# Corner tables of a deformable convolution written row by row by the stages ahead of it

## The edit

The table gets a guard of zeros at both ends and its rows are ordered as the slots are (partition, then slot). Both tables are written straight from SBUF, one row of six slots at a time, in six transfers. The LayerNorm, the pointwise product and the offsets of layer 2 move into the mixture of layer 1 (`PointwiseNext`), two chunks behind the experts; the LayerNorm of layer 3 moves into the mixture of layer 2 (`TableNext`). All loops over chunks of the mixture, in all three layers, are written out instead of looped. `l2a` is gone, `l3a` keeps the halo and the offset convolution, and the corner stage gets more index arithmetic and a wait for the table.

```diff
+def write_table_row(sp, table, x, i, sem):
+    at = lambda p, row, j, r, c: (LEAD + p * S + row * BX + j) * CORNERS * C + (2 * r + c) * C
+    own = x[:, i * BX:(i + 1) * BX]
+    for r, row, p in ((0, i, 0), (1, i - 1, 0) if i else (1, BY - 1, -NX)):
+        pairs = bass.AP(tensor=own.tensor, offset=own.offset, ap=[own.ap[0], [C, BX - 1], [1, 2 * C]])
+        put = lambda where, dims: bass.AP(tensor=table.tensor, offset=table.offset + where, ap=[[S * CORNERS * C, P]] + dims)
+        sp.dma_start(put(at(p, row, 0, r, 0), [[CORNERS * C, BX - 1], [1, 2 * C]]), pairs).then_inc(sem, 16)
+        sp.dma_start(put(at(p, row, BX - 1, r, 0), [[1, C]]), own[:, BX - 1]).then_inc(sem, 16)
+        sp.dma_start(put(at(p - 1, row, BX - 1, r, 1), [[1, C]]), own[:, 0]).then_inc(sem, 16)
...
+class NormOfChunks:
...
+    def centre(self, dve, c):
+        link = chain(dve, self.steps, 3 * c)
+        x = self.x[:, self.chunk(c)]
+        link(dve.tensor_reduce(self.total[:], x, AX, ALU.add))
+        link(dve.tensor_scalar(self.total[:], self.total[:], -1.0 / C, None, ALU.mult))
+        dve.tensor_tensor(self.out[:, self.chunk(c)], x, self.over(self.total[:]), ALU.add).then_inc(self.centred, 1)
+    def squares(self, act, c):
...
+        act.activation(self.square[:], self.out[:, self.chunk(c)], ACT.Square).then_inc(self.squared, 1)
+    def variance(self, dve, c):
+        dve.wait_ge(self.squared, c + 1)
+        dve.tensor_reduce(self.var, self.square[:], AX, ALU.add).then_inc(self.steps, 1)
+        dve.wait_ge(self.steps, 3 * c + 3)
+        return dve.tensor_scalar(self.var, self.var, 1.0 / C, 1e-6, ALU.mult, ALU.add)
...
+class PointwiseNext:
...
+    def pool(self, pool, c):
+        pool.wait_ge(self.var_ready, c + 1)
+        pool.tensor_tensor(self.rstd[:], self.var[:], self.minus_half[:, 0:CH], ALU.pow).then_inc(self.rstd_ready, 1)
+    def turn(self, pe, m):
+        pe.wait_ge(self.norm.ready, m // 2 + 1)
+        pe.wait_ge(self.copied, m) if m else pe.wait_ge(self.taps_ready, 1)
+        for k in range(self.HALF):
+            mm = pe.transpose(self.ps_t[0:C, k * P:(k + 1) * P], self.xn[:, m * self.HALF + k], self.ident[:])
+        mm.then_inc(self.turned, 1)
+    def project(self, pe, m):
+        pe.wait_ge(self.copied, m + 1)
+        if m:
+            pe.wait_ge(self.points, m)
+        for k in range(self.HALF):
+            mm = pe.matmul(self.ps_o[:, k], self.xt[m % 2][:, k], self.both[:], start=True, stop=True)
+        mm.then_inc(self.made, 1)
+    def copy_points(self, act, m):
+        act.wait_ge(self.made, m + 1)
+        at = slice(m * self.HALF, (m + 1) * self.HALF)
+        act.activation(self.xp[:, at], self.ps_o[:, :, 0:C], ACT.Copy)
+        act.activation(self.off[:, at], self.ps_o[:, :, C:C + 2 * K2], ACT.Copy).then_inc(self.points, 1)
+    def sync(self, sp):
+        sp.wait_ge(self.cleared, 16 * 2 * len(self.tables))
+        for i in range(BY):
+            sp.wait_ge(self.points, -(-(i + 1) * BX // self.HALF))
+            write_table_row(sp, self.table, self.xp, i, self.written)
...
 def mixture_ffn(...):
-        NH_BUF = 2 if sampling else 4
+        NH_BUF = 2 if sampling or points else 4
             def root(c):
                 pool.wait_ge(s["var"], c + 1)
-                pool.tensor_tensor(rstd[:], var[:], minus_half[:], ALU.pow).then_inc(s["rstd"], 1)
+                if following:
+                    pool.tensor_tensor(both_rstd[:], both_var[:], minus_half[:], ALU.pow).then_inc(s["rstd"], 1)
+                else:
+                    pool.tensor_tensor(rstd, var, minus_half[:, 0:CH], ALU.pow).then_inc(s["rstd"], 1)
...
             def chunk(i, sample, last_chunk=False):        # VectorE
+                if following and i:
+                    dve.wait_ge(s["added"], 2 * i)
+                    following.norm.centre(dve, i - 1)
                 if sampling and not last_chunk:
                     norm(i + NORM_AHEAD, False)
+                elif following:
+                    follow(i - 1)
                 combine(i, sample, last_chunk)
...
-            if sampling:
-                with dve.Fori(0, sampled_chunks) as i:
-                    chunk(i, True)
-            with dve.Fori(sampled_chunks, NCH - 1) as i:
-                chunk(i, False)
-            chunk(NCH - 1, False, True)
+            for i in range(NCH):
+                chunk(i, i < sampled_chunks, i == NCH - 1)
...
 def corner_points(...):
-            if corner_table:
-                corner_table.sync(sp)
+            sp.wait_ge(table_written, 16 * ROW_WRITES * BY)
...
-            link(dve.scalar_tensor_tensor(out=over[:], in0=corner[0][:], scalar=float(W), in1=corner[1][:], op0=ALU.mult, op1=ALU.add))
-            link(dve.tensor_scalar(index[:], over[:], image_base[:, 0:1], None, ALU.add))
+            flat = base_y
+            link(dve.scalar_tensor_tensor(out=flat[:], in0=corner[0][:], scalar=float(BX), in1=corner[1][:], op0=ALU.mult, op1=ALU.add))
+            for a, (cells, jump) in enumerate(((BY, NX * S - BY * BX), (BX, S - BX))):
+                c = corner[a][:]
+                link(dve.tensor_scalar(whole[:], c, 1.0 / cells, None, ALU.mult))
+                link(dve.scalar_tensor_tensor(out=over[:], in0=whole[:], scalar=float(cells), in1=c, op0=ALU.mult, op1=ALU.is_gt))
+                link(dve.tensor_tensor(over[:], whole[:], over[:], ALU.subtract))
+                link(dve.scalar_tensor_tensor(out=flat[:], in0=over[:], scalar=float(jump), in1=flat[:], op0=ALU.mult, op1=ALU.add))
+            link(dve.tensor_scalar(index[:], flat[:], image_base[:, 0:1], None, ALU.add))
```

More of the change, by code:

```diff
@@ L632, with __init__, sync @@
+class TableNext:
+    def __init__(self, st, X, xn, table, table_written, var, rstd):
+        self.xn, self.table, self.written = xn, table, table_written
+        self.norm = NormOfChunks(st, X, xn, var, rstd)
+    def sync(self, sp):
+        for i in range(BY):
+            sp.wait_ge(self.norm.ready, -(-(i + 1) * BX // CH))
+            write_table_row(sp, self.table, self.xn, i, self.written)
 E_N, HID = 8, 128
@@ L658, in mixture_ffn @@
         square = st.sb("square", [P, CH, C])
-        total, var, rstd, minus_half = (st.sb(n, [P, CH]) for n in ("total", "var", "rstd", "minus_half"))
+        total = st.sb("total", [P, CH])
+        both_var, both_rstd, minus_half = (st.sb(n, [P, 2 * CH]) for n in ("var", "rstd", "minus_half"))
+        var, rstd = both_var[:, 0:CH], both_rstd[:, 0:CH]
         xt = st.sb("xt", [P, CT])
@@ L727, in _ @@
                     root(c)
-            with pool.Fori(sampled_chunks, NCH - 1) as i:
-                root(i + NORM_AHEAD)
+            for i in range(sampled_chunks, NCH):
+                if i + NORM_AHEAD < NCH:
+                    root(i + NORM_AHEAD)
+                if points and i:
+                    points.pool(pool, i - 1)
+            if points:
+                points.pool(pool, NCH - 1)
+            if following:
+                for c in range(NCH, NCH + 2):
+                    root(c)
         @block.vector
@@ L734, in _ @@
             over = lambda t: t[:].unsqueeze(2).to_broadcast([P, CH, E_N])
+            norm_count = lambda c: NORM_STEPS + (1 if following and c >= 2 else 0)
             def norm_steps(c, first_pass):
-                link = chain(dve, s["norm"], c * NORM_STEPS)
-                x = X[:, bass.ds(c * CH, CH), :]
+                link = chain(dve, s["norm"], sum(norm_count(n) for n in range(c)))
+                x = X[:, c * CH:(c + 1) * CH, :]
                 def mean():
@@ L757, in scale @@
                     dve.wait_ge(s["rstd"], c + 1)
-                    link(dve.tensor_tensor(xn[:], xn[:], rstd[:].unsqueeze(2).to_broadcast([P, CH, C]), ALU.mult))
+                    link(dve.tensor_tensor(xn[:], xn[:], rstd.unsqueeze(2).to_broadcast([P, CH, C]), ALU.mult))
+                    if following and c >= 2:
+                        following.norm.scale(dve, c - 2)
                 def split_parts():
@@ L850, in _ @@
             if sampling:
-                with dve.Fori(0, AHEAD) as c:
+                for c in range(AHEAD):
                     for k in range(CH):
@@ L903, in _ @@
                 pe.sem_inc(sampling.sum_read, 1)
-                with pe.Fori(0, AHEAD * ROUNDS) as r:
+                for r in range(AHEAD * ROUNDS):
                     for n in range(NBUF):
@@ L943, in chunk @@
                 for k in range(CH):
-                    down(i, k)
                     half = 1 - k // SLOTS
[L946 to L949, removed]
+                    if not points:
+                        down(i, k)
+                    if half or not last_chunk:
+                        for e in HIDDEN_AT[k % SLOTS]:
+                            up(i if half else i + 1, half, e)
+                    if points:
+                        down(i, k)
+                        if i >= 2 and k in (0, 3):
+                            points.turn(pe, 2 * (i - 2) + k // 3)
```

(77 more changed lines are left out.)

315 lines of the change are left out of this document (166 added, 149 removed).

## The computation

```python
# layer 1, second half, and layer 2, second half: mixture of 8 experts on every token
x = x + mixture(layernorm(x))                 # top 2 of 8, 64 -> 128 -> 64, gelu

# layer 2, first half: deformable depthwise convolution
h  = layernorm(x) @ pw_w.T                    # pointwise product
of = h @ off_w.T + off_b                      # 2 * 9 offsets per token
# nine points per token: bilinear from the four corners of h around each point
x  = x + sum_k dw_w[:, k] * bilinear(h, place + tap_k + of_k)

# layer 3, first half: modulated deformable convolution (DCNv2)
n  = layernorm(x)
of = conv3x3(n, w_off) + b_off                # 18 offsets and 9 masks per token
x  = x + sum_k w_dcn[:, :, k] @ (mask_k * bilinear(n, place + tap_k + of_k))
```

## The kernel as it stood

| | us |
|---|---|
| median of three runs | 3961.67 (3956.61 to 3966.16) |
| profiled execution: time, span | 3953.09, 3951.3 |
| PE, DVE, POOL, ACT busy | 2420.4, 2337.0, 1690.9, 825.9 |
| `l1f` | 1340 to 1604 |
| `l2a` | 1604 to 1674 |
| `l2c` | 1674 to 1818 |
| `l2f` | 1818 to 2729 |
| `l3a` | 2729 to 2930 |
| `l3c` | 2930 to 2963 |
| `l3g` and the selection | from 2963 |

### Its profile

One profiled execution on the slowest core, in us unless ns is written; L12 is line 12 of the kernel. 1 busy time (PEld: TensorE's weight loads), 2 busy tenths in 40 slices (PEclk: granted clock), 3 DMA queues, 4 the chain that ended last, 5 costly groups with the idle time before them and its releaser, 6 DMA issues. The chain is left out here.

```text
span 3951.3 us, 38335 instructions
## 1 busy us (share of the span) xinstructions
PE 2420.4 (61%) x13640; PEld 1866.5 (47%) x13640; DVE 2337.0 (59%) x2861; ACT 825.9 (21%) x1310; POOL 1690.9 (43%) x1501
## 2 busy tenths in 40 slices
PE   3868996961777899602667777776642454444451
PEld 2768995960333689501244444445212443334341
DVE  5983886121999488522456666667025666666656
ACT  2242542011332255210011111112110111111110
POOL 2000002001888100104777777762007777777730
PEclk7986997985898899755778888887875555555555
DMA  1000000014000000144333333330433333333321
GB/s 27 1 1 10 0 0 10 1 29 48 0 0 0 9 0 0 33 86 105 105 94 103 102 102 102 102 93 7 80 75 114 102 102 102 102 101 100 102 64 25
DMA packets 95353, 221.30 MB, mean 56 GB/s; under 512 B 35212, under 2 KB 47140, under 8 KB 94485
## 3 DMA queue, kind: packets, MB, share of 16 engines
q0 software_dynamic: 62208, 169.95, 14.9%
q1 hardware_dynamic: 33045, 50.05, 6.8%
HBM read 190.95 MB, written 28.96 MB: 56 GB/s over the span
## 5 line engine op out<-in xcount | busy, mean ns | idle before, releaser
L1683 POOL DMA_INDIRECT l3g_rows<-l_table,l_index x648 | 627.3, 968 | 196.9 <-issue 195.3
L1683 POOL DMA_INDIRECT l2f_rows<-l_table,l_index x648 | 620.5, 958 | 197.3 <-issue 194.3
L1733 PE MATMUL l2f_ps_sampled<-l2f_rows,ident 128*128 128x512 f32 (+1 forms) x1152 | 376.8, 485 | 243.0 <-DVE l2f_rows L1701 178.4
L1349 POOL TENSOR_TENSOR l1w_point<-l1w_hat_x,l1w_hat_a 128x1296 f32<-128x1296 f32 x100 | 291.6, 2956 | 348.9 <-ACT l1w_hat_x L1310 234.5
L1733 PEld LDWEIGHTS l2f_ps_sampled<-l2f_rows,ident 128*128 128x128 f32 x1152 | 199.3, 209 | 419.0 <-DVE l2f_rows L1701 247.7
L1394 PE MATMUL l1w_ps_acc<-l1w_part,ident 128*128 128x384 f32 x600 | 236.4, 542 | 198.0 <-DVE l1w_part L1369 198.0
L1707 DVE TENSOR_REDUCE l3g_sampled<-l3g_rows 128x576 f32<-128x2304 f32 x72 | 293.3, 4074 | 2.5
L1394 PEld LDWEIGHTS l1w_ps_acc<-l1w_part,ident 128*128 128x128 f32 x600 | 118.2, 209 | 316.1 <-DVE l1w_part L1369 220.7
L1701 DVE TENSOR_TENSOR l2f_rows<-l2f_rows,l2f_ps_near_weight 128x2304 f32<-128x2304 f32 x72 | 183.5, 2548 | 110.2 <-DMA l2f_rows<-l_table,l_index 109.6
L2110 PE MATMUL l3g_ps_turn<-ident,l3g_sampled 128*128 128x128 f32 (+1 forms) x360 | 93.0, 422 | 234.7 <-DVE l3g_sampled L1707 234.7
L2118 PE MATMUL l3g_ps_out<-l_taps_w,l3g_sampled_t 128*128 128x64 f32 (+1 forms) x720 | 182.4, 424 | 61.2 <-ACT l3g_sampled_t L2156 61.2
(11 more groups left out here) (527 smaller groups left out, 5157.2 us busy)
## 6 DMA issues: line engine op xcount, KB each, us to landing
l2f_rows<-l_table,l_index POOLq DMA_INDIRECT x648
l3g_rows<-l_table,l_index POOLq DMA_INDIRECT x648
l_table<-l2c_table_rows SPq DMA_DIRECT2D x64, 144.0 KB
l_table<-l3a_table_rows SPq DMA_DIRECT2D x64, 144.0 KB
l1w_v_halo<-v_image SPq DMA_DIRECT2D x16, 320.0 KB
l2c_table_halo<-l_image SPq DMA_DIRECT2D x16, 182.0 KB
l3a_table_halo<-l_image SPq DMA_DIRECT2D x16, 182.0 KB
load_x_channels<-in_x SPq DMA_DIRECT2D x4, 576.0 KB
```

The costliest lines, as they stand in the source:

```text
L1349: pool.tensor_tensor(point[n % 2][:], hat_x[e][:], hat_a[(q * N + d) % 2][:], ALU.mult).then_inc(s["point"], 1)
L1683: pool.indirect_dma_start(out=self.rows[s % NBUF][:, k], out_offset=None, in_=self.table, in_offset=bass.IndirectOffsetOnAxis(ap=self.inde ...
L1733: mm = pe.matmul(out, self.ident[:], self.gather.rows[n][:, points, q * C:(q + 1) * C], start=(q == 0), stop=(q == CORNERS - 1))
```

## On the chip

Change in run time: -3.5%.

The changed kernel takes 3821.34 us (median of four runs, 3820.99 to 3821.71) against 3962.89 us; the ratio is 0.9645, 95% interval 0.9628 to 0.9661, so 141.6 us less. The forecast was 3808 us, with 3770 to 3850 as its range.

What follows compares the result with a forecast made beforehand. Bounds: TensorE for the expert stage, GpSimd's gathers for the sampled stages, table writes and barriers for the preparing stages. Terms -70 - 103 - 62 + 6 + 51 + 24 = -154 gave 3808 us, 8 in 10 between 3770 and 3850.

Steps and rivals of the forecast that it cites:

- its two largest terms: First corner stage (layer 2) without its table, 103 us less; second preparing stage (layer 3) without LayerNorm and image wait, 62 less.
- The corner stage of layer 2: Corner stage `l2c`: without the table, 33 us plus about 6 for eight more VectorE operations, say 41 instead of 144.
- The offset stage of layer 3: Preparing stage `l3a`: weights 8 us, halo turns about 25, 24 products at 0.48 + 3.80, near 139 instead of 201.
- The strongest rival of the forecast: Table writes: 21,500 small pieces each at 390 ns need 524 us, hold gathers some 175, end near 3985; slower 0.03.
- The move into the mixture of layer 1: Expert stage `l1f`: turns and projection add 33 us on the bound engine, 18 for start and tail, 51 in all.
- The step that missed: Gathering stage `l2f`: GpSimd's doubled root among the gathers 10 us, last two chunks without gathers about 14, 24 more.

## Review

### Why the prediction was right, and which of its terms was mis-sized

**The cause of the gain.** The change is 141.6 us faster because the corner tables no longer go over DRAM as an image, back with a halo, through pairs and out again while a barrier waits. With the table written row by row from SBUF, and both LayerNorms and the pointwise product left in stages of their own, the kernel took 3804.83 us against 3959.96, which is 155 us, more than the whole change gains. About 140 of these are in the stages that the table touches, and 12 in the mixtures of layers 0 and 1, whose loops over chunks are written out in that kernel too. Moving the part of layer 2 into the mixture ahead of it adds 20 us to the gain, and moving the LayerNorm of layer 3 takes 33 away.

The forecast had the gain in its two largest terms. The corner stage of layer 2 was to lose 103 us and lost 106.7 (143.6 to 36.9); its own terms, 33 us of VectorE work and 6 for eight more operations, make 39 us, which it took as 41. The offset stage of layer 3 was to lose 62 us and lost 62.6 (200.7 to 138.1); here the terms, 8, 25 and 24 products at 4.28 us, make 135.7, which it took as 139. Of these 62.6 us the table is 42.4 and the LayerNorm that moved away 20.2, as the stage takes 158.3 us with the new table and its LayerNorm still in it.

**Why the old writes were slow.** They moved 9.4 MB in 90.65 us with the DMA engines busy for 0.47 of their time. The Trainium skill says, on the page "DMA: Bandwidth & Descriptors", in the section "Why a DMA increments its semaphore by 16 and not by 1", that a transfer is spread over the largest number of engines up to 16 that divides the slowest dimension of both of its sides. Each old write had 8 partitions in that dimension, so 8 of 16 engines, and the share of 0.47 agrees. The new writes have 128; transfers of zeros from 128 partitions reached a share of 1.02, as the profile counts it, and 415 GB/s in one run. The old table writes of layer 2, then the zeros (us, busy time of PE, PEld, DVE, ACT and POOL, granted clock, DMA share, GB/s):

```profile
1723.00:1813.60 90.60, 0.00 (x0) 0.00 (x0) 0.00 (x0) 12.19 (x6) 0.00 (x0) 0.50 0.47 101
```

```profile
1374.00:1399.00 25.00, 0.00 (x0) 0.00 (x0) 0.00 (x0) 0.00 (x0) 0.00 (x0) 0.50 1.02 415
```

The spread is not the whole of it: 101 GB/s at a share of 0.47 are half as much for each busy engine as the 415 GB/s at 1.02, and why is not shown. Nor did any run keep the old way over DRAM and only spread its writes over all partitions. At 415 GB/s the 9.4 MB would take some 23 us instead of 90.65 (an estimate), so a good part of the gain may be had in that way alone.

**The small packets.** The strongest rival of the forecast was that some 21,500 pieces of 256 to 512 bytes for each table would back up and hold the gathers. They don't: the corner stage behind them took 36.9 us with its wait for the table and 37.1 us in a run that has neither writes nor wait, and in the gathering stage the writes cost about 4 us (969.1 against 965.2). The forecast reckoned with 130 ns a packet; the changed kernel's 66,695 packets in 5.1% of 16 engines' span are 47 ns each.

**The move into the mixture of layer 1** had been put at 33 us on TensorE and 18 for start and tail, 51 in all. Taken out alone it gave back 49.7 us (306.9 to 257.2), and TensorE's busy time in the stage fell by 37.3 us (280.8 to 243.5), so the term was right, with a little more of it on TensorE than forecast. What the forecast left out is that the loops over chunks were written out: the mixture without anything added takes 257.2 us where the looped one took 264.5, and the mixture of layer 0 went from 261.8 to 257.1.

**The step that missed** is the gathering stage, forecast at +24 us (10 for GpSimd's roots among the gathers, 14 for the last two chunks) and measured at +58. With the LayerNorm of layer 3 taken out of it the stage fell from 969.1 to 914.3 us, so the LayerNorm, with its row writes, owns all but 3 of the 58. In numbers:

- Among the gathers +19 us (835.5 before, 854.5 after, from the start of the first to the start of the last; the forecast had 10). With the root left at 8 columns, that is, without the part of it that the new LayerNorm needs, 12.3 us of these went away, so the roots were nearly right; without the row writes 3.5 went away, and 2.6 are still there with the whole LayerNorm taken out. For these two the forecast had nothing.
- The last chunk +22.4 us, and the one ahead of it +1. The forecast counted busy time there and did not look at what TensorE can do while it waits. The gelus of the chunk, which free TensorE's two buffers of hidden values, stand behind ScalarE's square for the new LayerNorm, and the square waits for VectorE; TensorE idled 7.87 us, and then the granted clock was at 1.2 GHz for the 35 us that were left. Some 11 of the 22.4 us are the clock: with the root left at 8 columns the wait was the same 7.87 us, the clock was back at 2.4 GHz 9 us behind it, and the last chunk took 32.4 us instead of 43.4. With the square moved behind the chunk's third gelu the clock came back as well and the last chunk took 30.6 us, so that run doesn't show that the square's place by itself is worth 12.8.
- Behind the last chunk +15.6 us: a LayerNorm and then GpSimd's DRAIN, an instruction that closes the stage and ends 9 us after GpSimd's last operation. That last operation is now the root of this LayerNorm. Before, the DRAIN began 50 us ahead of the barrier and cost nothing. Without any row writes the stretch stayed at 16.8 us, so they are not its cause.

**So the second move did not pay.** The LayerNorm of layer 3 saves 20 us where it was (158.2 to 138.1 in its stage) and costs 55 in the gathering stage; with it put back the kernel took 3788.19 us, 33 us faster than the change as made. The forecast did not weigh this move by itself: it had the saving inside the 62 us of the offset stage, and set 24 us against it, 34 too few.

That 3821.34 us came near 3808 owes something to terms that cancel: 34 us too little for the gathering stage, against 9 too much for the mixture of layer 1, 4 too little taken from the corner stage, and 5 us less in the mixture of layer 0, which the forecast had left at its old time. Stages that it left alone are 6 us longer. By the profiled pair the forecast gain is 22 us too large (154 against 131.5); by the medians it is 13, since the profiled execution before was one of the faster ones of a kernel whose runs lie between 3951.21 and 3969.81 us. Both are luck.

What stays open: how the 44 us that are left in the gathering stage with the later square would split between its longer chain on VectorE and the rest; and why the clock came back within the last chunk in two kernels and not in three others, of which one that did and the three that didn't had the same 7.87 us of waiting ahead.

### What to carry to other kernels

Data that a barrier waits for while it goes to DRAM and back is the first thing to take off: write the final layout from SBUF as the rows come ready, with all 128 partitions in one transfer. Pieces of 256 and 512 bytes cost the stage that gathered beside them about 4 us here. Hiding a LayerNorm in another stage is a trade, to be reckoned for each stage: in a stage that TensorE bounds evenly a LayerNorm with a pointwise product cost 50 us and saved 71; in a stage bound by GpSimd, with roots on GpSimd and an end where one chunk has nothing to overlap with, a LayerNorm cost 55 and saved 20. For such a stage look at its last chunk and at what each engine does last, not at the average, and look twice at an instruction that waits for another engine and stands ahead of the work that feeds TensorE: here it left TensorE idle for 7.87 us. When two variants of a kernel differ by some 10 us, compare the granted clock of the same places before giving the difference to the edit; 11 of the 24 us that the shorter roots seemed to save were the clock's.

### What the runs showed of the hardware

- GpSimd's DRAIN at the end of a stage in which it had issued gathers ends 8.9 to 9.0 us after its last operation: it took 10.47 us in the kernel before, 11.84 in the changed one with and without its row writes, and 10.58 with the root at 8 columns. In the mixture of layer 1, where GpSimd issues no gathers, the same instruction takes 1.74 us and ends with the root.
- GpSimd's power on float32 grew with the columns: 1.67 us for 128x8, 2.93 for 128x16 and 3.19 for 128x18 (12.76 us for four).
- After 7.87 us without a matmul the granted clock was at 1.2 GHz for 35 us in which TensorE was busy 93% of the time (32.51 us). After the same 7.87 us in another kernel, and ahead of the same matmuls, it was back at 2.4 GHz after 9.3 us in which TensorE was busy for 9.15. So the wait alone doesn't tell how long the slow stretch lasts, and it was worth 11 us. After waits of 2.44 and 3.92 us the clock was back within a stretch of 22.8 us (mean 0.78).
- Pieces of 256 and 512 bytes moved no slower for each busy engine than the old larger ones: 41 GB/s at a share of 0.15, against 101 GB/s at 0.47.
- A wait in the queue of SyncE can hold TensorE: one small load behind 32 large ones came 55 us later, and TensorE stood still for 43.8 of them.
